# Local attention layers: the values stand in the array, the weights move, and sums divide ahead of turning

### Which function is being tuned?

```python
def local_attention(q, k, v):
    ...
    bk2, bv2 = (look(bk), look(bv))          # 64 keys and values for each window of 32 queries
    ...
    sim = jnp.einsum('bhwie,bhwje->bhwij', bq, bk2) * QK_SCALE
    sim = jnp.where(mask, -jnp.finfo(sim.dtype).max, sim)
    attn = jax.nn.softmax(sim, -1)
    out = jnp.einsum('bhwij,bhwje->bhwie', attn, bv2)
    return out.reshape(b, h, n, d)

def attn_layer(x, Wqkv, qs, ksc, Wo):
    ...
    out = local_attention(q, k, v)
    out = out.transpose(0, 2, 1, 3).reshape(b, n, INNER)
    return out @ Wo
```

### What was edited?

In the weighing, the values (64 keys by 64 dimensions) now stand on a 64x64 tile of the array and the turned weights (64 keys by 32 queries) move. Outputs come out with dimensions on partitions, as the output projection wants them. The column of ones is gone; the sums are taken by VectorE from the raised weights, and the weights are divided ahead of their turning, half by VectorE and half by GpSimd. The rows of the output weights are laid out to match. The order of work is changed on TensorE, ScalarE and VectorE.

```diff
-        vn = sb("ll_vn", [P, 2, 2, PAIRS, VROW])
+        vn = sb("ll_vn", [P, 2, 2, PAIRS, LD])
...
-        vw = sb("ll_vw", [P, 2, BLOCKS, PAIRS, VROW])
+        vw = sb("ll_vw", [P, 2, BLOCKS, PAIRS, LD])
...
+        zt = sb("ll_zt", [P, 2, 4, P])
...
-        o_ps = so[:, :, 0:4 * VROW].rearrange("p r (j n) -> p r j n", j=4)
+        z_ps = so[:].rearrange("p r (a n) -> p r a n", a=4)
...
@@ TensorE
                     def turn_weights(i):
                         if not c_:
                             return
-                        pe.wait_ge(weights_ready, kc + 1)
-                        if kc and i == 1:
-                            pe.wait_ge(o_stored, 2 * kc)
-                        if kc and i == 0:
+                        pe.wait_ge(weights_ready[i], kc + 1)
+                        if b:
+                            pe.wait_ge(q_stored, 2 * kb + i + 1)
+                        elif i == 0:
                             pe.wait_ge(y_added, kc)
...
-                        for p in range(4 * half, 4 * half + 4):
+                        wait_windows(pe, kc)
+                        pe.wait_ge(w_stored, 2 * kc + 2)
+                        for pair in range(0, PAIRS, 2):
                             for blk in range(BLOCKS):
                                 rows = slice(WIN * blk, WIN * blk + WIN)
-                                for r in range(2):
-                                    keys = slice(HALF * r, HALF * r + KEYS)
-                                    m = pe.matmul(o_ps[rows, r, p % 4, :], pts[keys, p, rows],
-                                                  vw[keys, par, blk, p, :], start=True, stop=True,
-                                                  skip_group_check=True)
+                                for p in (pair, pair + 1):
+                                    for r in range(2):
+                                        keys = slice(HALF * r, HALF * r + KEYS)
+                                        to = HALF * ((r + p) % 2)
+                                        m = pe.matmul(z_ps[to:to + LD, p % 2, p // 2, rows], vw[keys, par, blk, p, :],
+                                                      pts[keys, p, rows], start=True, stop=True,
+                                                      skip_group_check=True)
                         m.then_inc(weighted, 1)
...
                         if c_:
-                            pe.wait_ge(out_ready, 2 * kc + 2)
+                            pe.wait_ge(z_stored, 2 * kc + 2)
...
                     project(0)
                     project(1)
-                    turn_weights(1)
-                    turn_weights(0)
                     gate(gate_g, 0)
                     gate(gate_g, 1)
                     down(down_g)
                     turn_keys(1)
-                    weigh(0)
                     turn_keys(0)
                     project(2)
-                    weigh(1)
                     turn_queries(0)
                     center(norm_g)
                     turn_queries(1)
+                    turn_weights(0)
+                    turn_weights(1)
                     project(3)
+                    weigh()
+                    project(4)
                     variance(norm_g)
                     gate(gate_g, 2)
                     up(up_g, 2)
-                    project(4)
-                    turn_out(1)
-                    turn_out(0)
                     score()
                     project(5)
                     write_out()
...
@@ ScalarE
+                    def store_weighed(r):
                         if not c_:
                             return
                         if kc:
                             act.wait_ge(y_ready, kc)
-                        act.wait_ge(o_turned, 2 * kc + 2 - i)
-                        act.activation(ots[:, 4 * i:4 * i + 4, :], four(ring[:, i, :]),
-                                       ACT.Copy).then_inc(o_stored, 1)
+                        act.wait_ge(weighted, kc + 1)
+                        act.activation(zt[:, r], z_ps[:, r], ACT.Copy).then_inc(z_stored, 1)
...
                     square(0)
-                    store_weights(1)
-                    store_weights(0)
                     keep_chunk(0)
                     keep_chunk(1)
-                    square(1)
                     store_gate(gate_g, 0)
                     store_keys(1)
                     store_keys(0)
                     store_gate(gate_g, 1)
-                    square(2)
+                    keep_chunk(2)
                     store_queries(0)
-                    keep_chunk(2)
                     square_centered(norm_g)
                     store_queries(1)
+                    store_weights(0)
+                    store_weights(1)
+                    square(1)
+                    square(2)
+                    keep_chunk(3)
                     square(3)
-                    keep_chunk(3)
+                    store_weighed(0)
+                    store_weighed(1)
                     store_gate(gate_g, 2)
                     log_variance(norm_g)
-                    store_out(1)
-                    store_out(0)
                     store_values(0)
                     rstd(norm_g)
-                    gelu(gate_g)
                     store_values(1)
                     norms()
+                    gelu(gate_g)
                     exponentials()
                     keys_before()
...
@@ VectorE
-                        dve.reciprocal(rec[:, half, :, :, None], o_ps[:, :, :, LD:LD + 1]).then_inc(inverted, 1)
...
+                        dve.wait_ge(raised, kb + 1)
+                        dve.tensor_reduce(sums[:], pw[:], AX.X, ALU.add).then_inc(summed, 1)
...
+                        dve.reciprocal(rec[:], sums[:]).then_inc(inverted, 1)
+                        dve.wait_ge(inverted, kb + 1)
+                        dve.tensor_tensor(pw[:, 0:4], pw[:, 0:4], rec[:, 0:4, :, None].to_broadcast([P, 4, 2, KEYS]),
+                                          ALU.mult).then_inc(weights_0, 1)
...
                     norm(kb, 2, q_normed)
-                    sum_squares(0)
                     norm(kb, 3, q_normed)
                     multiply_gate(up_g, 0)
                     add_group(down_g)
-                    divide(0)
+                    sum_squares(0)
                     multiply_gate(up_g, 1)
                     cosine(0)
-                    divide(1)
+                    cosine(1)
+                    cosine(2)
                     sum_squares(1)
-                    cosine(1)
                     sum_squares(2)
-                    cosine(2)
+                    cosine(3)
                     sum_squares(3)
-                    cosine(3)
                     multiply_gate(up_g, 2)
                     clamp()
                     shift()
+                    norm(k, 1, k_normed)
+                    norm(k, 0, k_normed)
                     add_y(kc)
                     norm_group(norm_g)
-                    norm(k, 1, k_normed)
-                    norm(k, 0, k_normed)
+                    divide()
...
@@ GpSimd, at the end of its step
+                        pool.wait_ge(inverted, k)
+                        pool.tensor_tensor(pw[:, 4:8], pw[:, 4:8], rec[:, 4:8, :, None].to_broadcast([P, 4, 2, KEYS]),
+                                           ALU.mult).then_inc(weights_1, 1)
```

More of the change, by code:

```diff
@@ L40 @@
 PAIRS = LH // 2
-VROW = LD + 2
 FF = int(P * 4 * 2 / 3)
@@ L1082, in local_pipeline @@
         pts = sb("ll_pts", [P, PAIRS, P])
-        rec = sb("ll_rec", [P, 2, 2, 4])
-        otok = sb("ll_otok", [P, 2, 2, 4, LD])
-        ots = sb("ll_ots", [P, PAIRS, P])
+        sums = sb("ll_sums", [P, PAIRS, 2])
+        rec = sb("ll_rec", [P, PAIRS, 2])
+        zt = sb("ll_zt", [P, 2, 4, P])
         fx = sb("lf_xs", [P, GW])
@@ L1110, in tokens_of_group @@
             return slice(PAD + g % NG * GW, PAD + g % NG * GW + GW)
-        with phase(nc, "pads_clear", "keys_clear", "hidden_clear", "floors", "ones", "xs_even", "xs_odd",
+        with phase(nc, "pads_clear", "keys_clear", "hidden_clear", "floors", "values_clear", "xs_even", "xs_odd",
                    "scale_in", "qkv_in", "wo_in", "ffn_in",
@@ L1116, in local_pipeline @@
                    "scaled_cos", "scaled_sin", "rotated", "squares_summed", "clamped", "logged", "norms_ready",
-                   "k_normed", "q_normed", "k_turned", "q_turned", "w_turned", "o_turned", "k_stored", "q_stored",
-                   "w_stored", "o_stored", "k_before", "scored", "max_ready", "shifted", "weights_ready",
-                   "weighted", "inverted", "out_ready", "y_ready", "y_added",
+                   "k_normed", "q_normed", "k_turned", "q_turned", "w_turned", "k_stored", "q_stored",
+                   "w_stored", "k_before", "scored", "max_ready", "shifted", "raised", "summed", "inverted",
+                   "weights_0", "weights_1", "weighted", "z_stored", "y_ready", "y_added",
```

(102 more changed lines are left out.)

### What does the profiler show before the change?

The page is one execution under the profiler, slowest core; times in us unless marked ns, Lnnn a source line. Parts: engine busy times, 40 slices in busy tenths (PEclk is TensorE's granted clock), DMA queues, the critical chain, the costliest instruction groups (busy, mean ns, idle before and its releaser), DMA issues. The chain is left out here.

```text
span 6048.9 us, 182928 instructions
## 1 busy us (share of the span) xinstructions
PE 5472.2 (90%) x75696; PEld 3129.3 (52%) x75696; DVE 4317.5 (71%) x6171; ACT 3658.5 (60%) x6894; POOL 2387.9 (39%) x1785
## 2 busy tenths in 40 slices
PE   8777999767998999999999995999799999999998
PEld 5423444322333666666666662333366666666665
DVE  4345666246774988888888884777488888888886
ACT  1222555333665777777777772566577777777776
POOL 3100000000000766666766760000376666666664
PEclk8888999887999999999999997899899999999999
DMA  0022110011101333333333222110133333233332
GB/s 13 11 50 27 27 27 2 8 32 26 17 17 42 78 85 81 82 81 81 83 79 92 71 71 56 20 30 1 61 84 82 86 75 93 72 88 76 85 76 57
DMA packets 221138, 336.64 MB, mean 56 GB/s; under 512 B 49330, under 2 KB 97266, under 8 KB 219282
## 3 DMA queue, kind: packets, MB, share of 16 engines
q1 hardware_dynamic: 207724, 296.40, 21.1%
q10 hardware_dynamic: 12600, 28.68, 1.9%
HBM read 80.96 MB, written 10.56 MB: 15 GB/s over the span
## 5 line engine op out<-in xcount | busy, mean ns | idle before, releaser
L953 ACT ACTIVATE s_p<-ca_s 128x512 f32<-128x512 f32 (+3 forms) x1920 | 912.6, 534 | 875.7 <-PE ca_s L829 525.8
L1769 POOL TENSOR_TENSOR ll_tm<-ll_raw,ll_tab 128x512 f32<-128x512 f32 x768 | 1114.3, 1461 | 595.0 <-ACT ll_raw L1449 593.1
L992 DVE TENSOR_REDUCE ca_mx<-ca_a 128x1 f32<-128x1024 f32 (+2 forms) x960 | 988.9, 1061 | 464.3 <-PE ca_a L829 330.3
L1757 POOL TENSOR_TENSOR ll_rp<-ll_rp,ll_tm 128x512 f32<-128x512 f32 x768 | 1043.6, 1359 | 432.9 <-DVE ll_rp L1617 402.8
L1216 PE MATMUL ll_proj<-l_qkv,ll_xs 128*128 128x512 f32 x2304 | 1174.9, 608 | 20.7 <-DMA ll_xs<-l_xa 19.0
L1617 DVE TENSOR_TENSOR ll_rp<-ll_raw,ll_tab 128x512 f32<-128x512 f32 x768 | 819.1, 1067 | 0.0
L854 PE MATMUL ca_a<-ca_k,ca_q 72*128 72x512 bf16 (+3 forms) x1920 | 579.2, 373 | 141.3 <-DMA ca_k<-s_k 116.1
L1648 DVE TENSOR_TENSOR ll_rp<-ll_rp,ll_rn 128x512 f32<-128x512 f32 x768 | 598.0, 819 | 63.2 <-ACT ll_rn L1518 61.7
L884 PE MATMUL ca_s<-ca_q,ca_k 75*128 75x512 bf16 (+3 forms) x1920 | 588.4, 363 | 13.5 <-ACT s_p L953 11.2
L871 PE MATMUL ca_o<-s_p,s_v 128*32 128x512 f32 (+3 forms) x3840 | 473.6, 566 | 65.5 <-DVE s_ot L1014 60.2
L1627 DVE TENSOR_REDUCE ll_ss<-ll_sq 128x8 f32<-128x512 f32 x768 | 519.2, 676 | 11.0 <-ACT ll_sq L1440 10.8
(11 more groups left out here) (237 smaller groups left out, 8544.2 us busy)
## 6 DMA issues: line engine op xcount, KB each, us to landing
ll_vw<-ll_vn SPq DMA_DIRECT2D x1152, 132.0 KB
ll_vw<-ll_vn SPq DMA_DIRECT2D x768, 66.0 KB
l_qkv<-l_qkv ACTq DMA_DIRECT2D x30, 512.0 KB
ll_xs<-l_xa SPq DMA_DIRECT2D x384, 32.0 KB, 1.9
lf_xs<-l_xb SPq DMA_DIRECT2D x96, 128.0 KB
ca_q<-s_q SPq DMA_DIRECT2D x81, 128.0 KB
ca_k<-s_k SPq DMA_DIRECT2D x81, 128.0 KB
l_wo<-l_wo ACTq DMA_DIRECT2D x10, 512.0 KB
```

The costliest lines, as they stand in the source:

```text
L953: act.activation(pt[:, s % 3, h, off:GW], s_ps[:, k % 3, off:GW], ACT.Exp).then_inc(b_exp, 1)
L992: dve.tensor_reduce(mx[:, h:h + heads, i, s], scores[:, :, 0:width], AX.X, ALU.max).then_inc(event_done, 1)
L1757: pool.tensor_tensor(rp[:, par, i, :], rp[:, par, i, :], tm[:, i % 2, :], ALU.add).then_inc(rotated, 1)
L1769: pool.tensor_tensor(t, r, w.to_broadcast([P, 8, 2, LD // 2]), ALU.mult).then_inc(scaled_sin, 1)
```

### How fast was the old version?

| | |
|---|---|
| time, median of 3 | 6043.76 us (6034.4 to 6055.34) |
| the profiled execution's own time | 6050.99 us |
| its span | 6048.9 us |
| TensorE matmul busy | 5472.2 us (90%) |
| TensorE weight load busy | 3129.3 us (52%) |
| VectorE busy | 4317.5 us (71%) |
| ScalarE busy | 3658.5 us (60%) |
| GpSimd busy | 2387.9 us (39%) |

### Faster or slower?

The changed kernel takes 6895.8 us (median of 4, 6865.77 to 6923.6), beside 6049.55 us for the kernel before in the same comparison: a ratio of 1.14 (95% interval 1.134 to 1.1461), slower by 846 us, or 4.4 us for each of the 192 tiles. Its profiled execution has a span of 6909.3 us.

What follows compares the result with a forecast made beforehand. TensorE, nearly never idle in the local layers, was taken as the bound: 16.9 - 1.0 + 3.1 - 0.6 = 18.4 us a tile, 0.9 more, times 192 = 170 us. Forecast 6210 us, 8 in 10 between 6060 and 6360.

Steps and rivals of the forecast that it cites:

- The transposes of the outputs: TensorE in the local layers' tiles: the eight turnings of outputs go, 0.97 us less a tile.
- The weighing would stay at 1.6 us: TensorE's 128 weighing instructions a tile: fewer moving columns, but more columns loaded and fewer tiles standing, so 1.6 us as before.
- The forecast's strongest case for a faster kernel: Local tiles: weighing halves to 0.8 us, waits come to 1.0 us; 16.7 us a tile, about 5890 us; faster 0.16.
- the forecast's own sum: TensorE's time for a local tile: 16.9 - 1.0 + 3.1 - 0.6 = 18.4 us, 0.9 more than before.
- The fourth projection would wait 1.4 us for the second square: TensorE before the fourth projection: ScalarE squares the second only behind both stores of turned weights, about 1.4 us idle.
- The queries' turning would wait 1.0 us: TensorE before turning queries: both keys must be stored, which ScalarE reaches late, behind the exponentials; 1.0 us idle.
- The scores would wait 0.4 us: TensorE before the scores: both stores of weighed values (1.2 us), with one 0.86 us projection and signalling between; 0.4 us.
- Waits of 3.1 us, 0.6 of them filled: TensorE's new idle a local tile: about 2.8 to 3.1 us, some 0.6 filled by the feed-forward's matmuls.
- The three waits named: TensorE's new waits a tile: fourth projection 1.4 us, scores 0.4 us, turning of queries 1.0 us.
- The step that failed most: TensorE in the local tiles: its work counted at the earlier kernel's full clock, with no term for a lower clock.

### Why was the prediction wrong?

The direction was right and the size was not: 6210 us were forecast, 0.9 us a tile, and 6895.8 us were measured, 4.4 us a tile. The main cause of the outcome is the new order of work, with the division of the weights ahead of their turning: in the stretch from 3000 to 3600 us it makes TensorE stand still 3.5 us a tile instead of 0.6, and these gaps bring the granted clock down from 1.00 to 0.91, which stretches the rest. With the square of the second projection and the scalings of the queries put earlier, and nothing else changed, the kernel took 6396.26 us, 500 us less. The new form of the weighing alone, in the old order, cost 53 us.

Step by step:

- The transposes of the outputs, 0.97 us a tile, would go. They went, 1536 instructions of them, and the waits alone cost three times as much.
- The weighing would stay at 1.6 us. It takes 2.00 us at full clock, 0.42 us more, though the moving side has half the columns. Put alone into the kernel before, it cost 0.28 us a tile. So the shorter moving side wins nothing here; that half as many tiles work side by side is a likely reason, which no run takes apart. The Trainium skill, TensorEngine Tiling (Array Packing), section Available Configurations, has eight tiles of 64x32 and four of 64x64. The rows show the two shapes; how many tiles work at once no run here shows. The forecast's strongest case for a faster kernel, a weighing of 0.8 us, was not near. Its 16.7 us a tile also came from 17.5 us, which hold 0.6 us of idle, while the forecast's own sum began at 16.9; begun there it gives 16.1.
- The fourth projection would wait 1.4 us for the second square. It waited 1.33 us each time, and with the square alone put earlier the kernel took 6560.69 us. This wait held, in place and size; only its worth was larger than its length, 335 us instead of 255.
- The queries' turning would wait 1.0 us for ScalarE's stores of the keys. The wait of keys and queries was 1.1 us, close by luck, since its cause was another: VectorE scales the queries only behind exponentials, sums, reciprocal and division, and the scalings ran at 1163 ns, beside GpSimd's products, instead of 794. With these scalings alone put ahead of the division the kernel took 6555.75 us; they ran at 687 ns there, so place and speed both changed, and how much either is worth is open.
- The scores would wait 0.4 us for ScalarE's stores of the weighed values. They waited 1.5 us in 27 tiles, under 0.1 us a tile.
- Waits of 3.1 us, 0.6 of them filled, would leave 2.5 us of idle a tile. The three waits named add up to 2.8 us, and nothing gives the 3.1. Measured they come to 2.5 us, but the whole idle time is 3.5 us. The other 1.0 us was not in the sum: the third projection waits for ScalarE's copies (0.4 us), the turning of the weights for the stores of the queries (0.3 us), and several smaller waits make up the rest.
- The step that failed most is one that the sum did not have. The prediction took all of TensorE's work at the full clock of the kernel before and counted only the idle time that the waits add. The clock did not stay: TensorE is busy 18.6 us a tile, while 16.9 - 0.97 + 0.42 = 16.35 us would be its work at full clock, so about 2.2 of the 4.6 us that a tile loses in the stretch read here are the clock (an estimate). Two dead matmuls a tile in the gaps, 2.0 us of added work, brought the granted clock back to 1.00, TensorE's other work to 16.6 us a tile, 2.0 us less than in the change, and the time down to 6736.33 us, 159 us less than without them.

With the three missing terms in it, the sum comes out: 18.4 + 1.0 of idle + 0.4 of weighing + 2.2 of clock = 22.0 us a tile, where 22.1 was measured. The clock's term is itself taken from the busy time, so the sum shows that nothing large is left over and is no second proof. The tile's 17.5 us before fit 412 projection instructions, 34.3 tiles in 600 us; the 68 stores that the forecast took them from give 17.6.

That TensorE runs at half its clock after it was less busy is what the Trainium skill, TensorE: Matmul & The Clock Gate, section Part 1: The HAM clock gate, says: throttled is the default, and activity lifts it. This trace agrees: TensorE was busy for 7.27 of 11 us, and the 12 us behind ran at a granted clock of 0.51.

What stays open: the kernel with both moves is still 350 us above the kernel before. TensorE is idle 2.2 us a tile in it, against 0.6 before, so most of the rest is waiting too. Its trace names the waits, but none of them was taken out alone. How much of the queries' wait comes from VectorE and GpSimd slowing each other was not taken apart. And how much of the 350 us is order and how much lies in the longer way of the weights (sums, reciprocal and product between exponentials and turning) was not tried.

### What carries over to other kernels?

In this kernel TensorE ran nearly without gaps, and there a wait cost twice: its own length, and the clock of what followed. The change took 1.0 us of work a tile from TensorE and gave back 2.9 us of waits and about 2.2 us of slower clock. So follow each semaphore of a new order through the engine that answers it, with the instructions that stand ahead of the answer in that engine's list, before counting what is saved. When the loss is there, look at the granted clock and at the largest releaser in the idle column first: here one line moved on ScalarE was worth 335 us. Two such gains need not add up: 335 and 340 us alone were 500 us together.

### What did the hardware show?

A kernel became faster by more work: 114 dead matmul instructions in 600 us, 58.3 us of TensorE's busy time, raised the granted clock of that stretch from 0.91 to 1.00, and the kernel took 159 us less than 6896.

VectorE's 128x512 products of two operands in SBUF take 0.68 us alone and up to 1.77 us where GpSimd computes, and the slowness went mostly with the overlap and not with the instruction: from the scalings (1163 ns in the change) to the cosine products (1434 ns, with the scalings ahead at 687) or to the division (1612 ns, with GpSimd's half taken away). VectorE and GpSimd of the changed kernel in one such piece:

```profile
3633.11 0.69 DVE L1654 TENSOR_TENSOR ll_p<-ll_p,ll_rec 128x512 f32<-128x512 f32 x1
3633.72 3.20 DVE L1639 TENSOR_TENSOR ll_rp<-ll_rp,ll_rn 128x512 f32<-128x512 f32 x2
```

```profile
3633.15 1.55 POOL L1771 TENSOR_TENSOR ll_p<-ll_p,ll_rec 128x512 f32<-128x512 f32 x1 [8.66 <-DVE ll_rec L1652]
3634.66 3.39 POOL L1764 TENSOR_TENSOR ll_tm<-ll_raw,ll_tab 128x512 f32<-128x512 f32 x2
```

Two scalings take 3.20 us while GpSimd's three products run beside them, and GpSimd's sine products take 3.39 us for two, where one alone takes 1.26 us. The Trainium skill, SBUF — State Buffer, section Who interferes with whom, has the rule for it: an instruction of VectorE with two inputs in SBUF and one of GpSimd that reads SBUF hold each other up. The trace agrees, and the reductions of VectorE to 8 sums, with one input, stayed at 672 to 677 ns throughout. One pair is the exception on VectorE's side: its half of the division, begun 0.04 us ahead of GpSimd's half in the piece shown, kept 0.69 us in all 27 tiles of the stretch (691 to 693 ns).

With 64 standing and 32 moving columns a weighing instruction took 15.6 ns (2.00 us for 128), with 32 standing and 66 moving 12.3 ns (0.79 us for 64), both at full clock: half the moving columns, with twice the standing ones, did not make it faster.
